# Context in five pieces, GpSimd held until the gates are done, gate spreads on VectorE and ScalarE, last store on two queues

### What does this kernel compute?

```python
x = x + tanh(g_xattn[0]) * einsum('bsd,sod->bso', layernorm(x), ctx_1024[itok])
xt = layernorm(x).reshape(n, d)
shared = relu(xt @ sW1 + sb1) @ sW2 + sb2
probs = softmax(xt @ router_W + router_b)
top_p, top_i = top_k(probs, 3)
cw = zeros((n, 15)).at[arange(n)[:, None], top_i].set(top_p)
h = relu(einsum('nd,edh->neh', xt, eW1) + eb1)
ye = einsum('neh,ehd->ned', h, eW2) + eb2
x = x + tanh(g_ffn[0]) * (shared + einsum('ned,ne->nd', ye, cw))
```

### What does the change do?

The context is loaded in pieces of 8, 8, 8, 4 and 4 matrices rather than four of 8; the last two groups of four are transposed behind the first norm's transposes and the x of chunk 0, and the last group is copied half by ScalarE and half by VectorE. In the prologue GpSimd waits for the gates with all but two of its low-part weight pieces, and an addition of the norm moves from it to VectorE. The router's matmuls of chunk 0 are made in two halves. VectorE copies the gates' parts and the first spread, ScalarE the others. There are 24 fillers rather than 30 at the start and 6 rather than 11 at the gates. In the plan of chunk 0, the steps of chunk 1 from norm2 to gates stand one expert earlier. The last chunk's output is stored from both queues, half of each half. Lines not shown are of the same kinds.

```diff
--- before.py
+++ after.py
...
-    AB_1 = dict(add=2, stats2=2, rsqrt2=3, norm2=6, transpose2=9, hi=8, lo=9, router=10, logits=10, exps=10, top3=10,
-                sums=11, gates=11, transpose3=12, copy3=12)
+    AB_1 = dict(add=2, stats2=3, rsqrt2=4, norm2=5, transpose2=8, hi=7, lo=8, router=9, logits=9, exps=9, top3=9,
+                sums=10, gates=10, transpose3=12, copy3=12)
...
-    CTX_LOADS = 4
-    ROWS = NMAT * P // CTX_LOADS // P
+
+
+    CTX_PIECES = [8, 8, 8, 4, 4]
+    CTX_GROUPS = [(n, j) for n, size in enumerate(CTX_PIECES) for j in range(0, size, TILES)]
+    CTX_COPIES_ACT, CTX_COPIES_DVE = 5, 4
...
-        return [0, 3, 5] if c == 0 else [11, 13, 15] if c == LAST else [1, 5, 9, 13]
+        return [0, 4, 5] if c == 0 else [11, 13, 15] if c == LAST else [1, 5, 9, 13]
...
-    W2_LO_POOL = [(4, 6), (6, 8)]
-    W2_LO_DVE = [(0, 4), (8, 12), (12, 16)]
+    W2_LO_POOL = [(0, 2), (2, 4)]
+    W2_LO_DVE = [(4, 8), (8, 12), (12, 16)]
...
+        def ctx_bank(m, k):
+
+            return z[0] if m == CTX_BANKS - 1 and k >= 2 else z[m % Z_BANKS]
+
+        def ctx_tiles(m, k, tiles):
+
+            n, j = CTX_GROUPS[m]
+            size, a = CTX_PIECES[n], sum(CTX_PIECES[:n])
+            dst = ctxT[:, a:a + size, :].rearrange("d m o -> d (m o)").rearrange("d (p j) -> d p j", j=size)
+            src = ctx_bank(m, k)[:, :].rearrange("d (j p) -> d p j", j=TILES)
+            return dst[:, :, j + k:j + k + tiles], src[:, :, k:k + tiles]
...
+        def store_tiles(eng, c, i, n, qs=range(Q)):
+            for q in qs:
+                rows = out.rearrange("b (c q i) d -> c q b i d", q=Q, i=TILES)[c, q, :, i:i + n, :]
+                eng.dma_start(rows, out_sb[c % 2][32 * q:32 * q + 32, i:i + n, :]).then_inc(out_stored[c % 2], 16)
...
-            for n in range(CTX_LOADS):
-                rows = ctx_w.rearrange("m o d -> (m o) d")[n * ROWS * P:(n + 1) * ROWS * P, :]
-                sp.dma_start(ctx_raw[:, n, :, :].rearrange("p j d -> p (j d)"),
-                             rows.rearrange("(p j) d -> p (j d)", j=ROWS)).then_inc(ctx_loaded[n], 16)
+            for n, size in enumerate(CTX_PIECES):
+                m = sum(CTX_PIECES[:n])
+                rows = ctx_w.rearrange("m o d -> (m o) d")[m * P:(m + size) * P, :]
+                sp.dma_start(ctx_raw[:, m:m + size, :].rearrange("p j d -> p (j d)"),
+                             rows.rearrange("(p j) d -> p (j d)", j=size)).then_inc(ctx_loaded[n], 16)
...
-            for later in range(X_EARLY, LAST):
+            for later in range(X_EARLY, LAST - 1):
...
+                    load_x(sp, LAST - 1)
                     load_x(sp, LAST)
 
-            sp.wait_ge(out_ready, LAST + 1)
-            for q in range(Q):
-                rows = out[:, LAST * POS + TILES * q:LAST * POS + TILES * q + 2, :]
-                sp.dma_start(rows, out_sb[LAST % 2][32 * q:32 * q + 32, 0:2, :]).then_inc(out_stored[LAST % 2], 16)
+            for half in range(2):
+                sp.wait_ge(out_ready, LAST + half + 1)
+                store_tiles(sp, LAST, 2 * half, 2, range(0, 2))
...
             def rsqrt_first(half):
                 own = slice(2 * half, 2 * half + 2)
-                pool.wait_ge(first_mean_var, half + 1)
-                pool.tensor_scalar(var_eps2[:, own], mean_var2[:, own, 1], EPS, None, ALU.add).then_inc(first_var_eps, 1)
                 pool.wait_ge(first_var_eps, half + 1)
                 pool.tensor_tensor(rstd2[:, own], var_eps2[:, own], minus_half[:, own], ALU.pow).then_inc(first_rstd, 1)
...
             rsqrt1(1)
-            for n in range(2, 4):
-                lo_w1(n)
             pool.wait_ge(gates_done, 1)
-            for n in range(4, len(W1_LO_POOL)):
-                lo_w1(n)
-            for n in range(len(W2_LO_POOL)):
-                lo_w2(n)
+            lo_w1(2)
+            lo_w1(3)
+            lo_w2(0)
+            lo_w2(1)
+            lo_w1(4)
+            lo_w1(5)
...
                 for i in range(TILES):
-                    mm = nc.tensor.transpose(z[m % Z_BANKS][:, i * P:(i + 1) * P], ctx_raw[:, n, j + i, :],
+                    if m == CTX_BANKS - 1 and i == 2:
+                        pe.wait_ge(ctx_copied_act, 3)
+                    mm = nc.tensor.transpose(ctx_bank(m, i)[:, i * P:(i + 1) * P], ctx_raw[:, sum(CTX_PIECES[:n]) + j + i, :],
                                              ident[:, :])
...
-                    pe.wait_ge(first_lo, 2)
+                    pe.wait_ge(first_lo, tiles[-1] // 2 + 1)
...
             def first_two():
 
+                router(0, range(0, 2))
                 pe.wait_ge(first_hi, 2)
                 pe.wait_ge(w1_hi_made, 1)
                 for u in range(2):
                     nc.tensor.matmul(z[u][:, :], w1_hi[:, u, :], x2_hi[0][:, :], start=True, stop=False)
-                router(0)
+                router(0, range(2, 4))
...
-            keep_awake(30, y_bank)
-            for m in range(CTX_BANKS):
+            keep_awake(24, y_bank)
+            for m in range(CTX_BANKS - 2):
                 transpose_ctx(m)
             transpose_xn(0)
             x_first()
+            for m in range(CTX_BANKS - 2, CTX_BANKS):
+                transpose_ctx(m)
             cross_first(0)
...
-            keep_awake(11, y_bank)
+            keep_awake(6, y_bank)
             transpose_gates(0)
             transpose_xn(1)
             keep_awake(3, y_bank)
...
+                whole()
+                if c > 0:
                     parts()
...
             copy_ctx(0)
+            copy_ctx(2)
+            copy_ctx(4)
             act.wait_ge(scales_loaded, 32)
             nc.scalar.activation(scales[:, :], scales_in[:, :], ACT.Tanh).then_inc(scales_ready, 1)
-            copy_ctx(2)
-            copy_ctx(4)
+            copy_xnT(0)
             copy_ctx(6)
-            copy_xnT(0)
+            copy_ctx(7, 0, 2)
...
             shared_t(0)
-            hi_t(0, 0)
             norm1(1, 0)
             norm1(1, 1)
             copy_gates(0)
+            copy_xnT(1)
+            hi_t(0, 0)
             act.wait_ge(ctx_transposed, CTX_BANKS)
-            copy_spread(0)
-            copy_xnT(1)
+            copy_spread(1)
             copy_spread(2)
-            copy_spread(3)
 
             for c in range(NCHUNK):
                 for u in range(NE):
                         shared_t(c)
                     if c > 0 or u > 0:
                         hi_t(c, u)
+                    if c == 0 and u == 1:
+                        copy_spread(3)
...
-            act.wait_ge(out_ready, LAST + 2)
-            for q in range(Q):
-                rows = out[:, LAST * POS + TILES * q + 2:LAST * POS + TILES * q + 4, :]
-                act.dma_start(rows, out_sb[LAST % 2][32 * q:32 * q + 32, 2:4, :]).then_inc(out_stored[LAST % 2], 16)
+            for half in range(2):
+                act.wait_ge(out_ready, LAST + half + 1)
+                store_tiles(act, LAST, 2 * half, 2, range(2, Q))
...
+                own = slice(2 * half, 2 * half + 2)
+                dve.wait_ge(first_mean_var, half + 1)
+                nc.vector.tensor_scalar(var_eps2[:, own], mean_var2[:, own, 1], EPS, None, ALU.add)\
+                  .then_inc(first_var_eps, 1)
...
-            def copy_gates_first():
+            def copy_parts_first():
                 dve.wait_ge(gates_transposed, 1)
-                nc.vector.tensor_copy(gatesT[0][3 * BLOCK:GATE_ROWS, :], att_bank[3 * BLOCK:GATE_ROWS, :])\
-                  .then_inc(gatesT_copied, 1)
+                nc.vector.tensor_copy(gatesT_parts[0][:, :], att_bank[0:PARTS_ROWS, :]).then_inc(gatesT_parts_copied, 1)
...
-            copy_ctx(7)
+            copy_ctx(7, 2, 2)
...
             lo_first(0)
+            stats1(1, range(0, 2))
             lo_first(1)
-            stats1(1)
+            stats1(1, range(2, 4))
             means1(1)
             shift_logits(0)
             dve.wait_ge(biases_copied, 2)
             top_three(0)
             sum_exps(0)
             gates(0)
-            low(0, 0)
-            copy_gates_first()
-            lo_w2(0)
+            copy_parts_first()
             dve.wait_ge(ctx_transposed, CTX_BANKS)
-            copy_spread(1)
+            copy_spread(0)
 
             for c in range(NCHUNK):
                 for u in range(NE):
                     if u > 0:
                         scale(c, u)
-                    if on_dve(c, u - 1) and (c > 0 or u > 1):
+                    if on_dve(c, u - 1):
                         low(c, u - 1)
                     if c == 0 and u == 4:
                         lo_w1(0)
                     if c == 0 and u == 6:
+                        lo_w2(0)
+                    if c == 0 and u == 8:
                         lo_w2(1)
-                    if c == 0 and u == 8:
+                    if c == 0 and u == 12:
                         lo_w2(2)
```

(78 more changed lines are left out.)

### Where does the old version spend its time?

How to read it: one execution, slowest core, us unless ns; L and a number is a source line. 1 busy time by engine, 2 the same in 40 slices (tenths; PEclk the granted TensorE clock), 3 DMA queues, 4 the chain that set the end, 5 groups by cost and what they waited for, 6 DMA issues and landing times.

```text
span 246.4 us, 4840 instructions
## 1 busy us (share of the span) xinstructions
PE 234.1 (95%) x1362; PEld 188.2 (76%) x1362; DVE 186.7 (76%) x526; ACT 138.2 (56%) x265; POOL 163.2 (66%) x181
## 2 busy tenths in 40 slices
PE   7689899889999999999999999999999999999992
PEld 7557688568878887788778887888878878877881
DVE  3588997967799588977898689966897698745551
ACT  2276756646845883468427762579346645554431
POOL 2226786848995866496848966597459764897740
PEclk9999999999999999999999999999999999999997
DMA  5893398438873599479416962395018801880101
GB/s 192 289 309 104 99 351 273 127 97 294 301 244 99 179 373 307 113 241 405 130 49 172 405 217 58 92 375 223 3 48 281 354 7 49 274 364 3 43 1 43
DMA packets 30540, 46.73 MB, mean 190 GB/s; under 512 B 4377, under 2 KB 23098, under 8 KB 28466
## 3 DMA queue, kind: packets, MB, share of 16 engines
q1 hardware_dynamic: 29936, 46.17, 55.8%
q10 hardware_dynamic: 578, 0.26, 0.5%
HBM read 36.73 MB, written 2.34 MB: 159 GB/s over the span
## 4 chain that ended last, share of the span: by engine, by line
PE 86%; DVE 6%; DMA 4%; issue 1%; SPq 1%; ACT 1%; POOL 0%; DVEq 0%; ACTq 0%
PE z L595 12%; PE y_bank L625 12%; PE y_bank L626 12%; PE y_bank L624 12%; PE z L597 11%; PE z L596 11%; DMA gates_all<-in_ctx 4%; PE att_bank L514 2%; PE att_bank L571 2%; PE att_bank L676 1%; PE flip_bank L534 1%; PE small_bank L656 1%; PE flip_bank L476 1%; PE small_bank L555 1%; PE small_bank L553 1%
## 5 line engine op out<-in xcount | busy, mean ns | idle before, releaser
L424 POOL TENSOR_TENSOR t_lo<-t_all,t_hi 128x512 fp32r<-128x512 f32 x98 | 128.1, 1319 | 48.6 <-ACT t_hi L872 47.9
L872 ACT ACTIVATE t_hi<-t_all 128x512 fp32r<-128x512 f32 x128 | 78.8, 626 | 73.7 <-DVE t_all L1151 72.4
L1151 DVE SCALAR_TENSOR_TENSOR t_all<-z,neg_b1T,gates_all 128x512 f32<-128x512 f32 x120 | 87.7, 743 | 24.6 <-PE z L597 17.1
L595 PE MATMUL z<-x_hi,w_hi 128*128 128x512 f32 x126 | 53.1, 421 | 0.0
L625 PE MATMUL y_bank<-t_hi,w_lo 128*128 128x512 f32 x128 | 50.6, 395 | 0.0
L626 PE MATMUL y_bank<-t_lo,w_hi 128*128 128x512 f32 x128 | 50.5, 394 | 0.0
L624 PE MATMUL y_bank<-t_hi,w_hi 128*128 128x512 f32 x128 | 50.4, 394 | 0.0
L597 PE MATMUL z<-x_hi,w_lo 128*128 128x512 f32 x126 | 49.8, 395 | 0.0
L596 PE MATMUL z<-x_lo,w_hi 128*128 128x512 f32 x126 | 49.5, 393 | 0.0
L1160 DVE TENSOR_TENSOR t_lo<-t_all,t_hi 128x512 fp32r<-128x512 f32 x30 | 25.2, 842 | 9.2 <-ACT t_hi L872 6.5
L625 PEld LDWEIGHTS y_bank<-t_hi,w_lo 128*128 128x128 f32 x128 | 24.1, 188 | 5.8
(11 more groups left out here) (155 smaller groups left out, 271.4 us busy)
## 6 DMA issues: line engine op xcount, KB each, us to landing
gates_all<-gates_scratch SPq DMA_DIRECT2D x16, 1024.0 KB, 7.2
ctx_of_pos<-ctxT SPq DMA_DIRECT2D x112, 64.0 KB, 2.4
gates_all<-gates_scratch SPq DMA_DIRECT2D x14, 512.0 KB, 5.1
gates_all<-gates_scratch SPq DMA_DIRECT2D x8, 768.0 KB, 8.9
gates_all<-in_ctx SPq DMA_DIRECT2D x4, 512.0 KB, 7.0
x_sb<-in_x SPq DMA_DIRECT2D x30, 64.0 KB, 2.0
out_dram<-out_sb SPq DMA_DIRECT2D x28, 64.0 KB, 1.7
x_sb<-in_L_ffn_eW SPq DMA_DIRECT2D x1, 512.0 KB, 5.0
```

What stands on the lines that cost most here:

```text
L424: pool.tensor_tensor(t_lo[n][:, :], t[n], t_hi[n][:, :].bitcast(F32), ALU.subtract).then_inc(t_lo_made_pool, 1)
L595: nc.tensor.matmul(zu, w1_hi[:, u, :], x2_hi[p][:, :], start=True, stop=False)
L872: nc.scalar.activation(t_hi[n][:, :], t[n], ACT.Copy).then_inc(t_hi_made, 1)
L1151: nc.vector.scalar_tensor_tensor(t[n], z[u % Z_BANKS][:, :], neg_b1T[:, u:u + 1], gates_all[:, u - 1, :], ALU.max, ALU.mult).then_inc(t_re ...
```

### How long did it take before?

| | before |
|---|---|
| median time, 3 runs | 249.63 us (249.42 to 249.77) |
| profiled execution, its own time | 248.19 us |
| its span, first to last instruction | 246.4 us |
| mean granted TensorE clock | 0.995 |
| PE busy | 234.1 us (95%) |
| DVE busy | 186.7 us (76%) |
| POOL busy | 163.2 us (66%) |
| ACT busy | 138.2 us (56%) |

### What did the forecast say?

TensorE was taken to run almost without a gap from about 28 us, leaving the prologue, chunk 0's long wait and the tail to win: 1.2 + 1.2 + 0.4 = 2.8 us, so 246.8 us, range 245.3 to 248.8.

### Did it help?

Slower: a run takes 0.99% more time than it did.

The changed kernel takes 251.76 us (median of 4 runs, 251.02 to 253.42) against 249.52 us (248.98 to 249.77) of the kernel before on the same chip. The ratio is 1.0099 with a 95% interval of 1.0068 to 1.0131: it is 0.7 to 1.3% slower.

The account below looks back on a forecast made before the run.

Parts of the forecast that it names:

- the one on chunk 0: Chunk 0: TensorE's 2.1 us wait for chunk 1's gates shrinks, the plan bringing them one expert (1.4 us) forward; 1.2 us counted.
- the fewer fillers of the prologue: Slower case, chance 0.06: lower TensorE clock in part of the prologue, GpSimd's later backlog stalling the first experts; 250.8 us.
- Prologue: Work before TensorE runs almost without a gap: gains of 1.7 us in all, of which 1.2 us counted.
- The silence of GpSimd: Prologue: two VectorE operations on 128x60 return from 0.67 and 0.65 us to about 0.22, giving 0.87 us.
- The context order: Prologue: half as many transposes behind the last context piece, picks still near 13.95 us; gain 0 to 0.3, taken as 0.1.
- The addition on VectorE and the router in halves: Prologue, behind the picks: the two bring the logits about 0.4 us earlier.
- the spreads: Prologue: with no low part or weight split in front of the first scale, they give another 0.3 us.
- The end: Tail: ScalarE's four last stores (1.78 us) become two on each queue, so the last issue ends some 0.4 us sooner.

### Why was the prediction wrong?

The forecast was 246.8 us, faster with a chance of 0.88; measured were 251.76 us against 249.52, a ratio of 1.0099 (1.0068 to 1.0131). The main cause is the table row that puts chunk 1's norm2, transposes, router and gates one expert earlier: put alone into the kernel before, it made it 0.95% slower (252.13 us against 249.78), and with it alone taken back the changed kernel was as fast as the kernel before (249.31 against 249.78 us, ratio 0.9999, 0.9964 to 1.0035). TensorE's waits in chunk 0 rose from 2.1 us to 4.6 us in the changed kernel, and to 4.0 us with that row alone.

The step that failed is the one on chunk 0. It said that TensorE's wait of 2.1 us for the gates of chunk 1 would shrink by 1.2 us because their work comes one expert earlier. The wait grew to 2.5 us instead, and two new ones of 1.5 and 0.6 us came. The traces showed three things:

- Moving the entries of a table doesn't move the work when its engine is full. The gates were done at 50.28 us, before at 50.21. VectorE began the router's sums, from which they come, 0.88 us earlier and then lay twice under a GpSimd operation, 1.28 and 1.27 us for operations that take 0.22 us alone.
- The order of work on two engines turned against TensorE. The row puts the gates in front of activation 11 on VectorE, and behind that activation hang ScalarE's high part and its copy of xnT, which empties the bank that the gates' transposes write. The copy ran at 51.52 us and not 48.43, and the wait grew to 2.5 us. With sums and gates alone put back behind the activation it was 0.9 us, in an execution in which TensorE had been slowed before it, so how much of that is the order stays open.
- The row also moved the statistics of chunk 1 one expert later and its transposes one earlier. TensorE, which had not waited there, waited 1.5 us for norm2, and 0.6 us for the next chunk's norm. ScalarE's xn for norm2 began at 38.06 us, before at 38.15: it too came no earlier.

On top of these the clock fell. In the profiled execution the granted clock behind the wait of 2.5 us was 0.62 and then 0.50, which is 1.2 GHz, and TensorE needed 3.86 us for a stretch that took 2.39 us before. With 20 idle transposes put into that wait the kernel took 250.69 us, a ratio of 1.0036: about 1.6 us came back, of which the intervals leave 0.5 to 2.7. But the kernel before loses its clock too, in 13 of 22 executions against all four of the changed kernel (mean clock under 0.994). Where the clock stayed up, the row alone still cost about 2.3 us (251.09 us in two executions, against 248.77 us in nine), an estimate from few executions; with the idle transposes in it the changed kernel cost 1.1 us at such a clock (249.83 us in five). So by these numbers the waits are half of the median loss or more, and the exact split with the clock is open. The forecast had the clock only as the way in which it could be wrong, and tied it to the fewer fillers of the prologue (its 250.8 us for that case does not follow from its words, "2.5 us more than the gains kept", which give 252.1 us); with all fillers put back the kernel took 251.98 us, ratio 1.0108, so that is not it. In the profiled executions the clock fell behind TensorE's waits.

The other steps:

- Prologue, 1.2 us forecast, 0.8 us in the traces (29.97 against 30.78 us at the next z behind the attention of chunk 1). The silence of GpSimd gave what was said: the two operations on 128x60 took 0.19 and 0.22 us where they took 0.67 and 0.65, 0.9 us in all. The context order, taken as a gain of 0.1 us, cost time: VectorE's picks of the context began at 14.55 us and not 13.95, and on average 0.4 us later over six traces with the new order and two without it. The addition on VectorE and the router in halves, forecast at 0.4 us, won 0.27 us of it back by the logits, and the spreads, forecast at 0.3 us, won 0.24 us (the gates' transposes were 0.57 us ahead, the next z 0.81 us).
- That VectorE slows beside GpSimd was read rightly in the prologue and then not applied to the gates of chunk 1, where the trace before already showed a pair of casts at 1.36 us that take 0.29 alone. The Trainium skill's page "SBUF — State Buffer", section "Who interferes with whom", says that the port pair which VectorE shares with GpSimd is an exclusive lock, and that a VectorE instruction with two SBUF inputs contends with a GpSimd instruction that reads SBUF; the trace agrees, since the operation of 1.28 us ends at 46.18 us, and the first of the two low parts that GpSimd began at 44.82 us ends at about 46.08 (half of 2.52 us).
- The end, 0.4 us forecast, 0.3 to 0.4 us in the traces: right.

Where did the 1.1 us of the prologue and the end go, once the row was put back? Most of the prologue's part went into the wait for the gates of chunk 1. TensorE came to norm2's transposes 0.6 us earlier than before, but the gates' transposes started only 0.26 us earlier (50.01 us, was 50.27), and the wait was 2.4 us and not 2.1. The sum carried the prologue's gain through that wait whole. With the row put back and idle transposes in that wait the kernel took 248.44 us against 249.04, ratio 0.9965 (0.9944 to 0.9987), so that pair of edits does gain. How much of it is the rest of the change and how much the idle transposes is not shown, since the kernel before was not run with them. At a mean clock of 0.994 or more the gain was 0.2 us without the idle transposes (248.56 against 248.77 us) and 0.6 us with them (248.05 against 248.66 us).

### What carries over to other kernels?

Before moving a step earlier in a schedule in which each engine works through its own list, follow the engine that makes it, and look at what then stands behind it: here the gates came no earlier, and the copy that stood behind them held TensorE. A new wait of TensorE can be paid twice, once as idle and once by the clock behind it (here 1.47 us behind a wait of 2.5 us), so look at the clock of every execution and not of one, in the old kernel too: its profiled execution here was one without a fall. A gain in front of a wait is kept only if what ends the wait comes earlier as well. When several edits go in together, put the doubtful one alone into the old kernel: one row of a table cost more than all the rest won.

### What did the runs show of the hardware?

The clock does not fall behind each idle of TensorE. Over the eight profiled executions it was at 0.50 behind TensorE waits of 2.5 us (the changed kernel, and the row alone), 2.4 us (the row put back), 1.4 and 1.5 us (with the prologue's fillers back, and with the gates back), and 1.5 us in the prologue (the row put back with fillers at the gates). All six executions that have the new context order waited 1.5 us at that place in the prologue, and the clock fell in that one alone. It stayed at 1.00 behind 2.1 us (the kernel before), behind the waits of 1.5 us in three of the five executions that waited 1.4 or 1.5 us for norm2, and behind all waits of the changed kernel with fillers in the longest. The Trainium skill's page "TensorE: Matmul & The Clock Gate", Part 1, has the clock at one of two levels by how busy TensorE was of late; the rows agree, with stretches at 1.00 and 0.50 and those between them mixed.

So one and the same kernel runs with and without a fall. Of the 22 executions of the kernel before on one chip, the nine with a mean granted clock of 0.994 or more took 248.77 us on average and the other 13 took 249.95 us, 1.2 us more; on the other chip it was 248.66 us (13 executions) and 249.77 us (six), 1.1 us more. The kernel with the row put back and fillers at the gates ran from 247.75 to 248.86 us, 1.1 us apart, where the kernel before ran from 247.88 to 249.96 us on the same chip, 2.1 us apart.

A fall can be longer than the wait in front of it: with sums and gates of chunk 1 put back, the clock stood at 0.50 behind 1.5 us of idle for some 6 us (42 to 48 us), with TensorE busy throughout.
